# An alignment, attention and expert kernel: six distance slots with a split last read, spare matmuls, and weights asked for sooner

### What does this kernel compute?

```python
def _align_one(small, large):          # small: 1500 context rows, large: 56 tokens
    D = _pairwise_euclidean(small, large)
    R = _dtw_cost(D)                   # R[i,j] = D[i,j] + min(R[i-1,j], R[i,j-1], R[i-1,j-1])
    i_idx, j_idx, valid = _backtrack(R, T_small, T_large)
    contrib = small[i_idx] * valid[:, None].astype(small.dtype)
    return jnp.zeros((T_large, d), dtype=small.dtype).at[j_idx].add(contrib)
...
# x (16, 56, 128), ctx (16, 1500, 128)
x = x + tanh(g_xattn[0]) * vmap(_align_one)(ctx, _layernorm(x))
x = x + tanh(g_ffn[0]) * experts_top1_gelu(_layernorm(x))       # 8 experts, 128 -> 256 -> 128
x = x + tanh(g_xattn[1]) * attention(_layernorm(x), ctx, mask)  # 16 heads of 8
x = x + tanh(g_ffn[1]) * experts_grouped_top2_silu(_layernorm(x))
```

### What does the change do?

It has two halves. In the distance stage Dt gets six slots instead of four and the context ring ten instead of eleven; X is zeroed by VectorE and loaded ahead of the constants; ScalarE takes the first layernorm's root before the first squares; the two zeroing matmuls and VectorE's small preparations move behind later units; GpSimd clears R in ten pieces, of which the last six wait for the first layernorm; `read(0)` to `read(2)` are issued one unit later, and `read(3)` is split by token rows into 14 and 42. From the backtrack on, `warm(n, bank)` puts n spare bf16 matmuls of 384 columns, whose results nobody reads, into TensorE's queue in eleven places; W1, W2, b2 and the mask are asked for at x_ps 1 instead of 2; and ScalarE takes over one of the two copies of the spread path.

```diff
@@ -27,7 +27,10 @@
 NG = (SLOTS - 1) // 2
 NU = 16
 UW = 2 * BR
-CTS = 11
+QF = 14
+CTS = 10
+DRING = 6
+RP = 5
 STEPS_AFTER = {11: (1, 2), 12: (2, 3), 13: (3, 4), 14: (4, 5), 15: (5, SLOTS)}
 UNIT = 1.0 / 256
 MID = 95
@@ -172,8 +175,8 @@
         Mk = VM[:].rearrange("p (c b q) -> p c b q", c=NC, b=NB)
         cT = [VM[:, 4 * UW * i:4 * UW * (i + 1)].rearrange("p (b k) -> p b k", b=4) for i in range(7)] + \
              [CA[:, 4 * UW * i:4 * UW * (i + 1)].rearrange("p (b k) -> p b k", b=4) for i in range(CTS - 7)]
-        cSq = CA[:, 16 * UW:24 * UW].rearrange("p (n b k) -> p n b k", n=2, b=4)
-        Dt = CA[:, 24 * UW:24 * UW + 16 * SW].rearrange("p (n u k c) -> p n u k c", n=4, u=2, k=2)
+        cSq = CA[:, 12 * UW:20 * UW].rearrange("p (n b k) -> p n b k", n=2, b=4)
+        Dt = CA[:, 20 * UW:20 * UW + 4 * DRING * SW].rearrange("p (n u k c) -> p n u k c", n=DRING, u=2, k=2)
         DR = nc.dram_tensor("dist", (NBLK // 2, NB, NQ, 2 * SW), F32, kind="Internal").ap()
         best = PS[:, 3, 0:2 * BR]
         nat = [CA[:, 0:8 * NC * 128].rearrange("p (b c d) -> p b c d", b=8, c=NC),
@@ -244,8 +248,9 @@
         d_half = sem("dist_psum")
         d_add = sem("dist_added")
         d_root = sem("dist_root")
-        d_wr = [sem(f"dist_written{i}") for i in range(4)]
+        d_wr = [sem(f"dist_written{i}") for i in range(DRING)]
         in_d = [sem(f"in_dist{k}") for k in range(NBLK)]
+        in_dl = [sem(f"in_dist_late{k}") for k in range(2)]
         w_min = sem("wave_min")
         w_row = sem("wave_row")
         w_shift = sem("wave_shifted")
@@ -337,6 +342,9 @@
 
             if t % LAG == 0 and t // LAG < NBLK:
                 eng.wait_ge(in_d[t // LAG], 16)
+            for k in range(2):
+                if t == LAG * (NBLK - 2 + k) + QF:
+                    eng.wait_ge(in_dl[k], 16)
 
         def slot(a, t):
 
@@ -360,11 +368,11 @@
 
         @block.sync
         def _(sp):
-            sp.dma_start(cst[:], cst_h[:, 0:cw]).then_inc(in_cst, 16)
             xs = x.rearrange("(t h) q d -> h q t d", h=2)
-            sp.wait_ge(pool_init, 1)
+            sp.wait_ge(x_zero, 1)
             sp.dma_start(X[0:NQ, :, :], xs[0]).then_inc(in_x, 16)
             sp.dma_start(X[64:64 + NQ, :, :], xs[1]).then_inc(in_x, 16)
+            sp.dma_start(cst[:], cst_h[:, 0:cw]).then_inc(in_cst, 16)
             def load(n):
                 kk, q = n // 4, n % 4
                 w = min(UW, NK - UW * kk)
@@ -372,29 +380,31 @@
                              keys_T[:, 4 * q:4 * q + 4, UW * kk:UW * kk + w]).then_inc(in_ct[n % CTS], 16)
 
             def write(n):
-                kk, q, r = n // 4, n % 4, n % 4
+                kk, q, r = n // 4, n % 4, n % DRING
                 sp.wait_ge(d_root, n + 1)
                 for h in range(2):
                     sp.dma_start(DR[kk, 4 * q + h:4 * q + 4:2].rearrange("u j c -> j u c"),
                                  Dt[64 * h:64 * h + NQ, r].rearrange("p u k c -> p u (k c)")).then_inc(d_wr[r], 16)
 
             def read(kk):
-                for i in range(4):
-                    sp.wait_ge(d_wr[i], 32 * (kk + 1))
-                for k in (2 * kk, 2 * kk + 1):
-                    w = min(SW, NK - BR * k + 1)
-                    sp.dma_start(Rv[k::NBLK, 1 + LAG * k:1 + LAG * k + NQ, 0:w],
-                                 DR[kk, :, :, SW * (k % 2):SW * (k % 2) + w]).then_inc(in_d[k], 16)
+                sp.wait_ge(pool_init, 2 * RP + 1)
+                for n in range(4 * kk, 4 * kk + 4):
+                    sp.wait_ge(d_wr[n % DRING], 32 * (n // DRING + 1))
+                for q0, q1 in ((0, NQ),) if kk < 3 else ((0, QF), (QF, NQ)):
+                    for k in (2 * kk, 2 * kk + 1):
+                        w = min(SW, NK - BR * k + 1)
+                        sp.dma_start(Rv[k::NBLK, 1 + LAG * k + q0:1 + LAG * k + q1, 0:w],
+                                     DR[kk, :, q0:q1, SW * (k % 2):SW * (k % 2) + w]).then_inc(in_dl[k % 2] if q0 else in_d[k], 16)
 
             for n in range(CTS):
                 load(n)
-            sp.wait_ge(pool_init, 3)
+            sp.wait_ge(pool_init, 1)
             for n in range(NU):
                 write(n)
                 if n + CTS < NU:
                     sp.wait_ge(d_half, 2 * n + 2)
                     load(n + CTS)
-                if n and n % 4 == 0:
+                if n >= 5 and n % 4 == 1:
                     read(n // 4 - 1)
             read(3)
             sp.dma_start(small[:], small_h).then_inc(in_small, 16)
@@ -408,12 +418,13 @@
             sp.dma_start(nat[0][0:KC], ctx.rearrange("b (p c) d -> p b c d", c=NC)[:, 0:8]).then_inc(in_nat, 16)
             sp.wait_ge(v_u, NV // 2)
             sp.dma_start(nat[1][0:KC], ctx.rearrange("b (p c) d -> p b c d", c=NC)[:, 8:16]).then_inc(in_nat2, 16)
-            sp.wait_ge(x_ps, 2)
+            sp.wait_ge(x_ps, 1)
             sp.dma_start(W1, w1.rearrange("e c h -> c e h")).then_inc(in_w1, 16)
             sp.dma_start(W2, w2).then_inc(in_w1, 16)
             sp.dma_start(b2d, b2_h).then_inc(in_b2, 16)
             for h in range(2):
                 sp.dma_start(msk8[NQ * h:NQ * h + NQ, :], mask).then_inc(in_mask, 16)
+            sp.wait_ge(x_ps, 2)
             sp.dma_start(W13, w13).then_inc(in_w13, 16)
             sp.dma_start(W2B, w2b).then_inc(in_w13, 16)
             sp.wait_ge(live_ok, 1)
@@ -432,9 +443,12 @@
 
         @block.gpsimd
         def _(pool):
-            pool.memset(X[:], 0.0).then_inc(pool_init, 1)
             pool.memset(Dt[:, :, :, :, 0:1].rearrange("p n u k c -> p (n u k) c"), BIG).then_inc(pool_init, 1)
-            pool.memset(R[:], BIG).then_inc(pool_init, 1)
+            RW = SLOTS * SW // (2 * RP) + 1
+            for i in range(2 * RP):
+                if i == RP - 1:
+                    pool.wait_ge(ln_out, 2)
+                pool.memset(R[:, RW * i:min(RW * i + RW, SLOTS * SW)], BIG).then_inc(pool_init, 1)
             pool.memset(vC[:], 1.0).then_inc(pool_init, 1)
 
             for t in range(1, SLOTS):
@@ -479,6 +493,11 @@
         def _(pe):
             ident = C("ident")
 
+            def warm(n, bank):
+
+                for i in range(n):
+                    pe.matmul(PS[:, bank, 0:384], weigh[:, 0, :], weigh[:].rearrange("p i d -> p (i d)"), start=True, stop=True)
+
             def project(n):
 
                 pe.wait_ge(a_in, 16 * n + 16)
@@ -548,15 +567,16 @@
                 if t % 2 and t >= 5:
                     weighed((t - 5) // 2)
 
+            transposes(1, 0)
             squares(0)
-            transposes(1, 0)
             transposes(1, 1)
             pe.wait_ge(ht_sb, 2)
-            for i in range(2):
-                last = pe.matmul(PS[:, 4 + i, :], C("zero")[0:1, :], C("ones")[0:1, 0:1].to_broadcast([1, 512]),
-                                 start=True, stop=True)
-            last.then_inc(v_z0, 1)
             for n in range(NU):
+                if n == 8:
+                    for i in range(2):
+                        last = pe.matmul(PS[:, 4 + i, :], C("zero")[0:1, :], C("ones")[0:1, 0:1].to_broadcast([1, 512]),
+                                         start=True, stop=True)
+                    last.then_inc(v_z0, 1)
                 squares(2 * n + 1)
                 crossed(2 * n)
                 if n + 1 < NU:
@@ -599,12 +619,16 @@
                     key_piece(i - KEYS_AT)
                 if VALUES_AT <= i < VALUES_AT + NB:
                     value_piece(i - VALUES_AT)
+                if i >= NV - 3 - 11:
+                    warm(1, 7)
+            warm(4, 7)
             pe.wait_ge(in_gather, 16)
             pe.wait_ge(b_place, 1)
             for k in range(NBLK):
                 last = pe.matmul(PS[:, 6, 0:NQ - 1], gather[:, k, :], place[:, 1 + LAG * k:LAG * k + NQ],
                                  start=(k == 0), stop=(k == NBLK - 1))
             last.then_inc(e_all, 1)
+            warm(4, 7)
             pe.wait_ge(e_tab, 1)
             pe.wait_ge(a_v, 4)
             W = NB * (NQ - 1) // 2
@@ -667,8 +692,11 @@
 
             for t in range(2):
                 transposes(2, t)
+                warm(3, 4)
                 pe.wait_ge(ht_sb, 3 + t)
                 last = pe.matmul(PS[0:16, 2 + t, :], S("wred"), HT[:, 4 * t:4 * t + 4, :], start=True, stop=True)
+                if t == 0:
+                    warm(8, 4)
             last.then_inc(lg_ps, 1)
             pe.wait_ge(in_w1, 32)
             hidden_a(0)
@@ -789,13 +817,17 @@
                     pe.wait_ge(a_min, NT * n)
                     project(n)
                     chunk(n)
+            warm(12, 6)
             for b in (*range(0, NB, 2), *range(1, NB, 2)):
+                if b == 1:
+                    warm(3, 6)
                 if b < 2:
                     pe.wait_ge(a_fin, b + 1)
                 last = pe.transpose(PS[0:64, b // 4, 112 * (b % 4):112 * (b % 4) + 112],
```

(50 more changed lines are left out.)

### Where does the old version spend its time?

One profiled execution on the slowest core, in us unless ns is written; L12 is line 12 of the kernel. 1 busy time (PEld: TensorE's weight loads), 2 busy tenths in 40 slices (PEclk: granted clock), 3 DMA queues, 4 the chain that ended last, 5 costly groups with the idle time before them and its releaser, 6 DMA issues.

```text
span 516.7 us, 7315 instructions
## 1 busy us (share of the span) xinstructions
PE 406.8 (79%) x2569; PEld 269.0 (52%) x2569; DVE 326.2 (63%) x863; ACT 213.3 (41%) x382; POOL 93.1 (18%) x155
## 2 busy tenths in 40 slices
PE   1599488588888697429987999976798469999995
PEld 0244134355555264225963667743676355666764
DVE  4734168598899699974750336677986363855444
ACT  3268266477777421203702433321687424222220
POOL 9100013233333222220010000002667000000000
PEclk9999797555555555555895899986799966999999
DMA  8979788933320033310029000000000000000001
GB/s 270 378 216 331 188 202 184 228 144 129 130 96 1 22 131 129 133 66 0 3 72 358 12 0 1 0 2 0 1 3 1 5 0 0 2 1 0 2 0 36
DMA packets 28024, 44.91 MB, mean 87 GB/s; under 512 B 3151, under 2 KB 25280, under 8 KB 27600
## 3 DMA queue, kind: packets, MB, share of 16 engines
q1 hardware_dynamic: 27984, 44.40, 27.7%
HBM read 38.52 MB, written 5.88 MB: 86 GB/s over the span
## 4 chain that ended last, share of the span: by engine, by line
PE 56%; DVE 19%; ACT 10%; DMA 8%; issue 6%; SPq 1%; POOL 0%; DVEq 0%; ACTq 0%; POOLq 0%
PE PS L654 10%; PE PS L664 5%; DVE mrow L1139 5%; PE PS L626 5%; PE PS L823 4%; PE PS L825 4%; PE PS L509 4%; PE PS L525 3%; PE PS L516 3%; PE PS L779 3%; DMA dist<-CA 3%; DVE mrow L1143 3%; PE PS L538 2%; PE PS L540 2%; ACT CA L1003 2%
## 5 line engine op out<-in xcount | busy, mean ns | idle before, releaser
L1207 DVE SCALAR_TENSOR_TENSOR X<-PS,sm,X 128x128 f32<-128x128 f32 x128 | 36.0, 344 | 35.5 <-PE PS L654 35.3
L525 PEld LDWEIGHTS PS<-R,cst 128*128 128x128 f32 x138 | 38.0, 312 | 37.4 <-issue 33.5
L444 POOL TENSOR_TENSOR diff<-R 128x188 f32<-128x188 f32 x70 | 34.8, 498 | 122.9 <-DVE PS L1106 122.9
L1113 DVE TENSOR_TENSOR_SCAN R<-PS,R 128x188 f32<-128x188 f32 x70 | 42.3, 604 | 10.6 <-ACT R L866 10.6
L525 PE MATMUL PS<-R,cst 128*128 128x1 f32 x138 | 33.3, 311 | 17.5 <-ACT R L866 15.9
L461 POOL TENSOR_TENSOR CA<-CA,mrun 112x2000 f32<-112x2000 f32 x8 | 28.2, 3529 | 103.6 <-DVE mrun L1293 103.6
L509 PE MATMUL PS<-CA,cst 128*64 128x376 f32 x128 | 29.0, 533 | 20.6 <-ACT CA L853 12.4
L1092 DVE TENSOR_SCALAR CA<-PS,st 128x376 f32<-128x376 f32 x32 | 19.3, 608 | 35.7 <-PE PS L516 24.7
L1038 ACT ACTIVATE CA<-PS 128x448 f32<-128x448 f32 x32 | 17.4, 543 | 56.9 <-PE PS L825 53.7
L1345 DVE TENSOR_TENSOR CA<-CA,PS 128x448 f32<-128x448 f32 x32 | 19.7, 620 | 25.7 <-ACT CA L1038 13.5
L654 PEld LDWEIGHTS PS<-CA 128*128 128x128 f32 x256 | 31.5, 195 | 6.9 <-issue 4.8
(11 more groups left out here) (190 smaller groups left out, 818.5 us busy)
## 6 DMA issues: line engine op xcount, KB each, us to landing
VM<-in_ctxT SPq DMA_DIRECT2D x8, 752.0 KB, 10.3
CA<-in_ctx SPq DMA_DIRECT2D x1, 6000.0 KB
R<-in_ctx SPq DMA_DIRECT2D x1, 6000.0 KB
dist<-CA SPq DMA_DIRECT2D x32, 165.4 KB
R<-dist SPq DMA_DIRECT2D x7, 661.5 KB, 9.0
CA<-in_ctxT SPq DMA_DIRECT2D x4, 752.0 KB, 11.5
VM<-in_ctxT SPq DMA_DIRECT2D x4, 744.0 KB, 8.4
CA<-in_w SPq DMA_DIRECT2D x2, 1024.0 KB, 7.8
```

What stands on the lines that cost most here:

```text
L444: pool.tensor_tensor(slot(diff[:, (t - 1) // 2 % 3], t - 1), Rv[:, t - 1, 1:SW], Rv[:, t - 1, 0:BR], ALU.subtract).then_inc(v_g, 1)
L525: pe.matmul(PS[:, 7, t:t + 1], C("shift"), Rv[:, t, BR:BR + 1], start=True, stop=True).then_inc(w_shift, 1)
L1113: dve.tensor_tensor_scan(Rv[:, t, 1:SW], slot(best, t), Rv[:, t, 1:SW], Rv[:, t, 0:1], ALU.min, ALU.add).then_inc(w_row, 1)
L1207: ins = dve.scalar_tensor_tensor(X[:, 4 * th + t, :], PS[:, 6 + th, 128 * t:128 * t + 128], cf[:, 4 * th + t, e:e + 1], X[:, 4 * th + t, : ...
```

### How long did it take before?

| | |
|---|---|
| time, median of 3 runs | 520.74 us (519.37 to 521.36) |
| the profiled execution's own time | 518.51 us |
| its span | 516.7 us |
| busy, share of the span | PE 79%, DVE 63%, ACT 41%, POOL 18% |
| chain that ended last, by engine | PE 56%, DVE 19%, ACT 10%, DMA 8%, issue 6% |
| DMA share of 0 to 20, 20 to 30, 30 to 50, 50 to 62 us | 0.96, 0.94, 0.89, 0.95 |
| granted clock of TensorE, 101 to 239 us | 0.50 |

### What was expected?

All four places were taken to lie on the chain that sets the end, with DMA load limiting the earlier start; 9, 5.5, 6 and 4 us sum to 24.5, so 496 us, range 485 to 508.

### Did it help?

Change in run time: -3.6%.

The changed kernel took 500.55 us (median of 4 runs, 498.54 to 504.6) beside 520.06 us of the kernel before on the same chip: a ratio of 0.9639, 95% interval 0.9566 to 0.9711, so faster. The profiled execution is the longest of the four, 504.6 us with a span of 502.8 us, 13.9 us under the span before.

The account below looks back on a forecast made before the run.

Parts of the forecast that it names:

- The start and the distance stage: Head and distance stage: root taken first, 3 to 5 us; split last read, about 5 us; estimate 9 us.
- After the backtrack: Gather, broadcasts, first path sums: spare matmuls raise the clock, halving each; with the split copy up to 7, estimate 5.5 us.
- The first experts: First hidden matmuls and router: weights asked for about 5.5 us sooner and a warm TensorE; estimate 6 us.
- The second experts: Half-clock TensorE work of 3.63 and 3.12 us and 4 us of hidden matmuls get shorter; estimate 4 us.
- The strongest way to a slower kernel: First wave steps held some 10 us by later reads, spare matmuls delaying needed ones, clock low: 524 us; slower 0.02.

Follow-up runs that it names:

- The first measurement of the changed kernel: The full change against the kernel before: 500.55 us, ratio 0.9639; the same kernel run again unaltered took 498.26 us, ratio 0.9596.
- the first trace: Profiled execution of the full change when first measured, against the kernel before: 504.6 us, span 502.8 us.
- both traces of the changed kernel: Two profiled executions of the full change, the second from an unaltered rerun: spans 502.8 and 496.3 us; the rerun's median 498.26 us, ratio 0.9596.

### Why the time fell by 20 us, and where the forecast of 496 us was right and wrong

**The main cause.** The gain comes in two parts of about the same size. The first is the distance half: alone it took the kernel from 519.6 to 509.0 us (ratio 0.9809, 0.978 to 0.9838). The second, from 509.0 to 498.3, is mostly the spare matmuls': added to all the rest they took the kernel from 507.2 to 498.3 us (ratios 0.9749, 0.9687 to 0.9811, and 0.9596, 0.9564 to 0.9627, which do not overlap), because TensorE's clock mostly rises earlier (6 to 9 us after the start of the matmuls that gather the path, in four traces of five, against 17 without) and stays up longer where they stand. Their worth is less sure than these medians look. The first measurement of the changed kernel (0.9639, 0.9566 to 0.9711) makes it 6 us and overlaps with the kernel without them, and of the 9 us between the traces of that pair 6.3 lie in the stretches that hold spare matmuls. The early weights and the split copy, without spare matmuls, are the 1.8 us between 509.0 and 507.2, not told apart from nothing. In the traces the early weights took 5.4 us off the stretch in front of the first experts, but that trace reached the gather 1.4 us later and had a lower clock behind the first experts, which took 2.1 us. The early weights were not taken away from the full change, so what they are worth beside the spare matmuls was not tried.

**The start and the distance stage: forecast 9 us, measured 10.6 in the time and 8.2 to 10.2 in the traces.** The forecast named both mechanisms: ScalarE's root no longer waits for the first context block, and a split last read lets the wave go sooner, with the DMA engines' load as the limit. That is what the traces show. The distance matmuls start at 16.7 us instead of 25.1, but the DMA share from 16 to 52 us goes from 0.94 to 1.06 (it adds up the packets' times, so it can pass 1), and only part of the lead is left once the wave's last wait for a read has ended. The forecast's "over 0.9 busy up to 62 us" holds on average; from 30 to 50 us it was 0.89. The gather after the backtrack came at 220.9 to 222.9 us in the five traces with the whole distance half, instead of 231.1. Of this lead, reading the last part whole again cost 2.6 to 4.6 us (the read that releases the wave then took 9.39 us and not 3.21), where the forecast had 5; going back to four slots cost 1.5 to 3.5 us. The rest, some 3 to 4 us, is the head's new order with the later reads, by subtraction and not by a run. The wave then stands at other reads: in the first trace from 75 us on ScalarE's timeline has three waits for reads, of 4.73, 0.68 and 2.76 us, where before there were two of 4.42 and 0.26; and the first step of all, at 55.39 us, waited 5.18 us for the first read. Its last wait ended 10.95 us sooner, but before it was step 14 that was let go last, and after, step 12; at the same step of the wave the lead is 8.3 us. The Trainium skill (DMA: Bandwidth & Descriptors, section "Two DMAs through the same engine are not ordered") says that within one queue of an engine the descriptors start in order; the smaller first part that was issued first landed first here, in 3.21 us.

**After the backtrack: forecast 5.5 us, measured -0.2 to 3.9.** The step that failed is that the spare matmuls raise the clock before the gather. The forecast had half of the gather's 3.63 us and of the broadcasts' 3.30 us go; the gather (16 matmuls that collect the path) took 3.63 us in both traces of the changed kernel, at the granted clock 0.50 (1.2 GHz), after eleven spare matmuls spread over the last backtrack steps and four behind them. In one trace the clock rose 6 us after the gather's start and the stretch to the end of the path sums fell from 35.8 to 31.9 us; in the other it rose 16 us after it, hardly sooner than before (17), and the stretch was 36.0 us. There the spare matmuls cost as much as they gave: four of them stand in TensorE's queue between the zeroing matmuls and the path sums, and at the half clock they took 1.46 us, so that the path sums began 13.1 us after the gather's start, where without any spare matmul it was 11.7 us. The split copy, which the forecast counted here, brought nothing at the half clock: with it alone the path sums began 11.7 us after the gather's start, before it 11.8, as the zeroing matmuls end last. In the three kernels without spare matmuls the clock rose 17 us after the gather's start; of five traces with them, four had the rise after 6 to 9 us and one after 16, and one of the four fell back 3.4 us later for 3.4 us. So the spare matmuls brought the rise forward by 8 to 11 us in four executions of five, and in none in time for the gather. What decides between 6 and 16 us stays open. The Trainium skill (TensorE: Matmul & The Clock Gate, section "What's actually happening") says that the activity is judged in a free-running window, which does not reset when the kernel starts, so that the point of change varies from run to run; it puts that at about 500 ns, and here two executions of one program differ by 10 us. The measurement decides: a rise that has been seen once is no figure to plan with.

**The first experts: forecast 6 us, measured 7.3.** This step held, and its surplus hides part of the misses elsewhere. From VectorE's second add of the path sums to the first output matmul the time fell from 20.8 to 13.5 us, in every trace with early weights and spare matmuls. With early weights alone it fell to 15.1, where with neither it was 20.5, so that the weights were 5.4 us of it and the warm TensorE 1.6; the first hidden matmuls took 1.77 us instead of 3.36 and no longer waited for DMA.

**What the forecast left out: the clock in attention.** From the first experts' first output matmul to the end of attention nothing was changed but the time at which it starts, and no spare matmuls stand there; yet the stretch took 122.6 us before and 125.4 and 123.4 us after. Its length follows the granted clock. Over all eight traces it was 121.6 us (twice) at a mean granted clock of 0.93, 122.6 at 0.91, 123.1 at 0.90, 123.4 at 0.89, and 125.2, 125.3 and 125.4 at 0.88. The kernel before lies in the middle of this row and changed kernels on both sides of it, so the change does not make this stretch longer as a rule; what decides the clock here was not found. Before (busy us of PE, PEld, DVE, ACT, POOL; clock; DMA share; GB/s), where attention begins:

```profile
350.00:356.00 6.00, 3.76 (x34) 1.94 (x34) 4.64 (x6) 1.11 (x1) 0.00 (x0) 0.66 0.00 0
356.00:362.00 6.00, 3.52 (x36) 2.18 (x36) 4.62 (x4) 0.00 (x0) 2.95 (x1) 0.62 0.00 0
```

and after, at the same place of the program, in the first trace:

```profile
336.00:342.00 6.00, 3.44 (x34) 1.72 (x32) 4.64 (x6) 0.79 (x1) 0.00 (x0) 0.50 0.00 0
342.00:348.00 6.00, 4.14 (x36) 2.80 (x36) 4.00 (x4) 0.00 (x0) 3.27 (x1) 0.50 0.01 3
```

The same work there gets the half clock throughout, where before a part of it had the full one.

**The second experts: forecast 4 us, measured 0.8 to 1.4 in the two traces.** The spare matmuls do raise the clock in this stretch, from a mean of 0.65 to 0.88 and 0.82, and the output projections take 2.05 us instead of 3.78. But twelve of them lie in TensorE's queue behind the attention loop. TensorE does nothing for 3.2 us after the loop, in which it waits for nothing that the profile shows; then the twelve take 4.02 us at the half clock, and the first transpose starts 3.5 us after its input was there. With these twelve left out the stretch took 25.9 us at a mean clock of 0.87, against 28.2 at 0.88 and 28.8 at 0.82, and the kernel 495.6 us instead of 498.3 (intervals that overlap). In one execution, that with the last read whole, the clock rose while the twelve ran; they took 3.42 us and the stretch 26.5. The forecast set no time against the spare matmuls here, and that TensorE comes to them late was not looked for.

**The sum.** Forecast 24.5 us. Stretch by stretch the first trace gives 8.2 - 0.2 + 7.3 - 2.8 + 1.4 = 13.9 us, the second 9.3 + 3.9 + 7.3 - 0.8 + 0.8 = 20.5 us, and the measured medians differ by 19.5 us. The direction, the mechanisms of three of the four stretches and the range held. What made the kernel slower than 496 us are the late rise of the clock after the backtrack (1.6 to 5.7 us), the twelve matmuls (2.3 us) and the clock in attention (0.8 to 2.8 us), less the 1.3 us that the first experts gave beyond the forecast. That the median lies only 4 us from the forecast owes something to luck: of the two traces one misses its sum of 24.5 us by 4 us and the other by 11, by how the clock fell. The strongest way to a slower kernel, later reads that hold the first wave steps by 10 us and a clock that stays low, came in part: the first read held the wave's first step for 5.18 us and the third one another step for 4.73 us, but the first step still came at 55.39 us instead of 68.18, and the stage's lead covered both.

### What carries over to other kernels?

Spare matmuls pay where TensorE idles beside a short chain and much work follows, but what they give is a likelihood, and where the clock stays low each one costs its own time: judge them over several executions and look in the trace for the time of the clock's rise, not for the count of matmuls. Never put them straight behind a loop on the critical chain before the trace has shown that TensorE gets to them at once; here that cost 2 to 3 us. Nor judge a small change by one trace while the clock differs: compare the granted clock of each stretch first. In a stage whose DMA engines are always busy, as here, an earlier start moved the wait rather than ending it, and a cheap gain was to split the one transfer that something waits for, so that the part that is needed first landed first.

### What did the runs show of the hardware?

- The clock of one program rose 6 us after the gather's start in one execution and 16 us in another, with the same instructions before it. In the first of them TensorE was busy 2.77 of 4 us from 216 to 220 us and 7.91 of the 8 us until the rise at 228.2 us; in the other it was busy 2.77 of 4 us from 216 to 220 us and all of the 15 us from 224 to 239 us, all at the granted clock 0.50.
- In the trace with the last read whole the clock rose for 3.4 us and fell back for 3.4 us, just before and while the path sums began.
- The same 1007 matmuls from the first experts' output to the end of attention took 121.6 us at a mean granted clock of 0.93 and 125.4 us at 0.88.
- After the attention loop TensorE's first instruction came 3.0 to 3.2 us after the loop's last one in the four traces that have spare matmuls there, with nothing to wait for. Before the change the first one waited 3.80 us for VectorE's normalizing, which is longer.
